# A GNN and mixture-of-experts kernel: new entry order, destinations spread by matmuls, last prior sums added by VectorE, one-hot tables compared from contiguous bfloat16 operands

### Which function is being tuned?

```python
h = x_hat @ W.T + b                       # x_hat = layernorm(x)
deg = segment_sum(1, row)                 # row = src and the loops, col = dst and the loops
norm = rsqrt(deg)[row] * rsqrt(deg)[col]
x = x + relu(segment_sum(norm[:, None] * h[row], col))
x = x + moe_ffn(layernorm(x))             # 16 routed experts, top 4, and 2 shared
```

### Which lines change?

One-hot tables a_src, b_src and a_dst16 are laid out with the edge block innermost and compared between two bfloat16 operands, one of them an index table that ScalarE writes once. The destinations of all edges are spread over the partitions by matmuls and copied out by ScalarE, in place of a broadcast DMA. W is loaded third, summed, biased and transposed ahead of super-block 0, and kept in place of wg_n. The degree roots of super-block 1 go by ScalarE and DVE. In super-block 2 DVE adds the prior sums to the PSUM sums (`total`), in place of identity matmuls and ScalarE copies. The s matmuls stand behind all sums, and the fetch ahead of parts of the layer-norm terms. The diff, cut to its core:

```diff
-        b_src = sb("b_src", [128, NB, T], BF16, early)
-        a_src = sb("a_src", [128, NB, P], BF16, early)
-        a_dst16 = sb("a_dst16", [128, NB, P], BF16, early)
+        b_src = sb("b_src", [128, T, NB], BF16, early)
+        a_src = sb("a_src", [128, P, NB], BF16, early)
+        a_dst16 = sb("a_dst16", [128, P, NB], BF16, early)
...
         idx_rows = sb("idx_rows", [NB, 2, P], I32, early)
...
-        quot = sb("quot", [128, 2, NB], F32, early)
...
         quot_r = sb("quot_r", [128, 2, NB], F32, early)
...
-        dst_bc = sb("dst_bc", [128, NE], I32, early)
+        dst_bc = sb("dst_bc", [128, NE], F32, early)
...
+        with ExitStack() as as_first:
+            wide_iota = sb("wide_iota", [128, P, NB], BF16, as_first)
...
-        SUM_CHUNKS = (((0, 3), (3, 6)), ((0, 3), (3, 6)), ((0, 4), (4, 7), (7, 8)))
...
+        SUM_CHUNKS = (((0, 3), (3, 5), (5, 6)), ((0, 2), (2, 4), (4, 6)), ((0, 3), (3, 6), (6, 8)))
...
-        DEG_COL, S_COL, GATE_COL = 128, NS * T, (NS + 1) * T
-        W_BANK = [0, 1, 2, 3]
+        DEG_COL, S_COL, GATE_COL, S_BANK, GATE_BANK = 128, 0, 0, 1, 2
+        W_BANK = [0, 1, 0, 1]
+        BC_BANK = [0, 1, 0, 1, 5]
...
-            sp.dma_start(dst_bc[0:P, :], dst.rearrange("(a e) -> a e", a=1).to_broadcast((P, NE))).then_inc(bc_in, 16)
+            sp.dma_start(wn[:, :, :], gnn_w.rearrange("(c p) i -> p c i", p=128)).then_inc(wn_in, 16)
+            sp.dma_start(gb[:, :], gnn_b.rearrange("(c p) -> p c", p=128), allow_slow_non_contiguous=True).then_inc(wn_in, 16)
...
-            for b in range(SUPER[0][1]):
-                sp.wait_ge(xe_in[b], 16)
-            sp.dma_start(wn[:, :, :], gnn_w.rearrange("(c p) i -> p c i", p=128)).then_inc(w_in, 16)
...
-                    sp.wait_ge(sum_ready, start + b_end)
+                    if s < NS - 1:
+                        sp.wait_ge(sum_ready, start + b_end)
+                    else:
+                        sp.wait_ge(total_ready, b_end)
...
-                for c in range(KC):
-                    load_w1(c)
+                load_w1(0)
+                load_w1(1)
                 write_sums(1)
+                load_w1(2)
+                load_w1(3)
...
                 load(1)
+                write_sums(2)
                 load(2)
                 sp.wait_ge(main_free, 1)
                 sp.dma_start(w2_n[:, 0:MC, :], re_w2.rearrange("(m a) f d -> (a f) m d", m=MC)).then_inc(w2_in, 16)
                 for row in (0, SH0):
                     sp.dma_start(w2_n[row:row + SF, MC, :], se_w2.rearrange("j f d -> (j f) d")).then_inc(w2_in, 16)
-                write_sums(2)
...
-            edge_rstd(1)
...
             gp.tensor_tensor(dis_src[0:P, :], deg_src[0:P, :], neg_half[0:P, :], ALU.pow).then_inc(dis_src_ready, 1)
+            edge_rstd(2)
             gp.memset(sums_a[0:P, :, :], 0.0).then_inc(a_cleared, 1)
-            edge_rstd(2)
             gather_prior(2)
...
+                pool.wait_ge(table_in, TABLE_IN[2])
                 clear_rows(1)
-                pool.wait_ge(s_ready, 4)
-                ln1(0)
-                ln1(1)
+                ln1_slope(0)
                 pool.wait_ge(rows_ready, 2)
                 pool.wait_ge(table_in, TABLE_IN[NS])
                 fetch(0)
+                ln1_shift(0)
                 fetch(1)
+                ln1(1)
...
-            sc.activation(sums_b[0:P, :, :].rearrange("p i d -> p (i d)"),
-                          zero4[0:P, 0:1].to_broadcast((P, KB * D)), ACT.Copy).then_inc(b_cleared, 1)
+            act.wait_ge(copied, 1)
+            sc.activation(wide_iota[0:P, :, :], row_iota_f[0:P, 0:P].unsqueeze(2).to_broadcast((P, P, NB)), ACT.Copy).then_inc(wide_ready, 1)
+
+            def spread_out(n):
+                act.wait_ge(bc_turned, n + 1)
+                sc.activation(dst_bc[0:P, n * GN:(n + 1) * GN], ps[0:P, BC_BANK[n], 0:GN], ACT.Copy).then_inc(bc_ready, 1)
+
+            def w_sums(c):
+                act.wait_ge(wn_in, 32)
+                sc.activation(wn[:, c, :], wn[:, c, :], ACT.Copy, accum_out=w_sum[:, c:c + 1]).then_inc(wsum_ready, 1)
+
+            def root(s):
+                act.wait_ge(e_var, 2 * s + 2)
+                sc.activation(e_sc[0:P, 4, slice(*SUPER[s])], e_sc[0:P, 3, slice(*SUPER[s])], ACT.Sqrt).then_inc(e_root, 1)
+
+            for n in range(2):
+                spread_out(n)
             for n in range(5):
                 turn_evacuate(n, AT_BANK[n])
+            w_sums(0)
+            w_sums(1)
             act.wait_ge(hot_ready, 3)
-            sc.activation(a_dst[0:P, :, :], a_dst16[0:P, :, :], ACT.Copy).then_inc(a_dst_ready, 1)
+            sc.activation(a_dst[0:P, :, :], a_dst16[0:P, :, :].rearrange("p q b -> p b q"), ACT.Copy).then_inc(a_dst_ready, 1)
+            for n in range(2, 5):
+                spread_out(n)
             for n in range(5, 10):
                 turn_evacuate(n, AT_BANK[n])
+            w_sums(2)
+            w_sums(3)
             act.wait_ge(inv_ready, 1)
             sc.activation(dis_root[0:P, :], inv_deg[0:P, :], ACT.Sqrt).then_inc(dis_rooted, 1)
-            act.wait_ge(e_var, 2)
-            sc.activation(e_sc[0:P, 4, 0:6], e_sc[0:P, 3, 0:6], ACT.Sqrt).then_inc(e_root, 1)
-            for b in range(*SUPER[0]):
-                scaled_high(b)
-            for i in range(3):
-                sum_out(0, i)
-            act.wait_ge(w_in, 80)
-            for c in range(KC):
-                op = sc.activation(wn[:, c, :], wn[:, c, :], ACT.Copy, accum_out=w_sum[:, c:c + 1])
-                if c < 3:
-                    sum_out(0, 3 + c)
-            op.then_inc(wsum_ready, 1)
-            act.wait_ge(wsum_ready, 3)
+            act.wait_ge(wsum_ready, KC + 2)
             for c in range(KC):
                 sc.activation(wn[:, c, :], wn[:, c, :], ACT.Identity, bias=beta[:, c:c + 1]).then_inc(w_biased, 1)
             for c in range(KC):
                 act.wait_ge(w_turned, c + 1)
-                sc.activation(wg_n[:, c, :], ps[:, W_BANK[c], :], ACT.Copy).then_inc(w_out, 1)
+                sc.activation(wn[:, :, c * 128:(c + 1) * 128], ps[:, W_BANK[c], :].rearrange("p (o q) -> p o q", q=128),
+                              ACT.Copy).then_inc(w_out, 1)
+            root(0)
+            for b in range(*SUPER[0]):
+                scaled_high(b)
+            act.wait_ge(hot_ready, 3)
+            sc.activation(sums_b[0:P, :, :].rearrange("p i d -> p (i d)"),
+                          zero4[0:P, 0:1].to_broadcast((P, KB * D)), ACT.Copy).then_inc(b_cleared, 1)
...
+            root(1)
+            sum_out(0, 5)
             for b in range(*SUPER[1]):
                 normalise(b)
...
             def first():
-                scale1(0)
                 act.wait_ge(w1_in, 16 * 2 * KC)
                 act.wait_ge(gate_in, 1)
                 act.wait_ge(s_summed, 1)
                 sc.activation(w1_hi[:, :, :, :], w1_n[:, :, :, :], ACT.Copy).then_inc(w_hi, 1)
+                scale1(0)
...
-            hot(a_src[0:P], quot, 0, P).then_inc(hot_ready, 1)
+            def hot16(out_ap, value, a, width):
+                return v.tensor_tensor(out_ap, value[0:P, a, :].unsqueeze(1).to_broadcast((P, width, NB)), wide_iota[0:P, 0:width, :],
+                                       ALU.is_equal)
+
+            dve.wait_ge(wide_ready, 1)
+            hot16(a_src[0:P], quot, 0, P).then_inc(hot_ready, 1)
             dve.wait_ge(node_ready, 6)
-            hot(b_src[0:P], rest, 0, T).then_inc(hot_ready, 1)
-            hot(a_dst16[0:P], quot, 1, P).then_inc(hot_ready, 1)
+            hot16(b_src[0:P], rest, 0, T).then_inc(hot_ready, 1)
+            hot16(a_dst16[0:P], quot, 1, P).then_inc(hot_ready, 1)
...
+            dve.wait_ge(wsum_ready, KC + 1)
+            v.tensor_scalar(beta[:, :], w_sum[:, :], 1.0 / D, None, ALU.mult).then_inc(wsum_ready, 1)
             edge_stats(*SUPER[0])
             edge_var(0)
-            edge_inverse()
+            edge_inverse(0)
...
-                deg_pick(n)
             edge_stats(*SUPER[1])
             edge_var(1)
+            edge_inverse(1)
+            deg_pick(2)
+            edge_refine(1)
+            edge_bias(1)
+            deg_pick(3)
             prior_pick(1)
...
-            v.tensor_tensor(w_sum[:, :], gb[:, :], w_sum[:, :], ALU.subtract).then_inc(wsum_ready, 1)
-            dve.wait_ge(wsum_ready, 2)
-            v.tensor_scalar(beta[:, :], w_sum[:, :], 1.0 / D, None, ALU.mult).then_inc(wsum_ready, 1)
-            edge_bias(1)
             dve.wait_ge(at_turned, 10)
...
             edge_newest(1)
-            dve.wait_ge(dis_src_ready, 1)
-            v.tensor_tensor(b_norm[0:P], b_dst[0:P], dis_src[0:P, :].unsqueeze(2).to_broadcast((P, NB, T)), ALU.mult).then_inc(b_norm_ready, 1)
-            edge_bias(2)
-            prior_pick(2)
-            for i in range(8):
-                edge_same_row(2, i)
-                edge_lo(12 + i)
...
             v.tensor_tensor(dis2x2[0:P, :], dis2[0:P, :], dis2[0:P, :], ALU.add).then_inc(s_ready, 1)
```

(187 more changed lines are left out.)

66 lines of the change are left out of this document (28 added, 38 removed).

### Where does the old version spend its time?

The page is one execution under the profiler, slowest core; times in us unless marked ns, Lnnn a source line. Parts: engine busy times, 40 slices in busy tenths (PEclk is TensorE's granted clock), DMA queues, the critical chain, the costliest instruction groups (busy, mean ns, idle before and its releaser), DMA issues.

```text
span 946.8 us, 12488 instructions
## 1 busy us (share of the span) xinstructions
PE 891.8 (94%) x4012; PEld 720.2 (76%) x4012; DVE 759.0 (80%) x1692; ACT 432.4 (46%) x733; POOL 361.8 (38%) x640
## 2 busy tenths in 40 slices
PE   5789568998999999999999999999999999999998
PEld 5567246876888888888888888888888888888876
DVE  8865758769898898988979888898888988877663
ACT  4556425544445444454444544445444454443431
POOL 8775575444242442424324244242442424110000
PEclk9879869999999999999999999999999999999999
DMA  4965440135453352533525345253352533421302
GB/s 125 244 108 153 155 109 7 29 81 137 86 148 108 82 152 68 145 104 85 152 68 149 89 99 151 68 150 89 98 152 66 151 94 92 105 60 58 88 11 77
DMA packets 74652, 99.23 MB, mean 105 GB/s; under 512 B 43831, under 2 KB 43831, under 8 KB 69587
## 3 DMA queue, kind: packets, MB, share of 16 engines
q1 hardware_dynamic: 49051, 89.01, 35.7%
q0 software_dynamic: 25536, 9.42, 5.1%
HBM read 54.80 MB, written 25.60 MB: 85 GB/s over the span
## 4 chain that ended last, share of the span: by engine, by line
PE 85%; DVE 9%; issue 3%; ACT 1%; SPq 1%; POOL 1%; DMA 0%; DVEq 0%; POOLq 0%; ACTq 0%
PE ps L1650 27%; PE ps L1688 22%; PE ps L1609 22%; PE ps L1681 4%; PE ps L1518 3%; PE ps L1707 2%; PE ps L1526 1%; SPq L390 1%; PE ps L1615 1%; PE ps L1696 1%; DVE z_tile L1166 1%; DVE e_stats L1000 1%; DVE blocks L1178 1%; PE ps L1583 1%; PE ps L1562 0%
## 5 line engine op out<-in xcount | busy, mean ns | idle before, releaser
L529 POOL TENSOR_TENSOR sc<-st 125x4 f32<-125x4 f32 x40 | 9.5, 237 | 357.1 <-DVE st L1157 188.3
L1688 PE MATMUL ps<-w_lo,h_hi 128*125 128x512 f32 x320 | 126.3, 395 | 0.0
L1688 PE MATMUL ps<-w_hi,h_hi 128*125 128x512 f32 x320 | 126.0, 394 | 0.0
L1688 PE MATMUL ps<-w_hi,h_lo 128*125 128x512 f32 x320 | 126.0, 394 | 0.0
L1650 PE MATMUL ps<-xT_hi,w_hi 128*128 128x500 f32 x380 | 108.2, 399 | 4.7 <-issue 3.0
L1225 DVE TENSOR_TENSOR x_tile<-ps,x_tile 125x512 f32<-125x512 f32 x80 | 54.3, 681 | 70.8 <-PE ps L1688 69.0
L555 POOL DMA_INDIRECT u_tile<-edge_sums,table_row x76 | 98.6, 1298 | 28.9 <-issue 21.6
L722 ACT ACTIVATE xn_tile<-x_tile,sc 125x512 f32<-125x512 f32 x80 | 58.7, 805 | 102.7 <-POOL sc L582 92.0
L759 ACT ACTIVATE h_hi<-hid 128x500 fp32r<-128x500 f32 x80 | 48.4, 625 | 122.0 <-DVE hid L1230 122.0
L1650 PE MATMUL ps<-xT_hi,w_lo 128*128 128x500 f32 x380 | 103.3, 394 | 0.0
L1650 PE MATMUL ps<-xT_lo,w_hi 128*128 128x500 f32 x380 | 102.1, 390 | 0.0
(11 more groups left out here) (242 smaller groups left out, 1810.9 us busy)
## 6 DMA issues: line engine op xcount, KB each, us to landing
xn_tile<-blocks SPq DMA_DIRECT2D x304, 64.0 KB, 2.0
x_tile<-in_x SPq DMA_DIRECT2D x20, 896.0 KB
z_tile<-blocks SPq DMA_DIRECT2D x272, 64.0 KB
out<-x_tile SPq DMA_DIRECT2D x19, 896.0 KB
x_tile<-in_x SPq DMA_DIRECT2D x20, 104.0 KB
edge_sums<-sums_a SPq DMA_DIRECT2D x3, 672.0 KB
out<-x_tile SPq DMA_DIRECT2D x19, 104.0 KB
edge_sums<-sums_b SPq DMA_DIRECT2D x2, 672.0 KB
```

Source lines behind the costliest of these rows:

```text
L529: tt(t[0:P, 0, :], stats[0:P, :, 1], stats[0:P, :, 4], ALU.add).then_inc(done, 1)
L1688: op = t.matmul(ps[0:P, ffn2_bank(g, j), :], lhs[:, m, j * P:(j + 1) * P], rhs[:, m, :], start=False, stop=m == MC - 1 and n == 2)
```

### What were the times without the change?

| | |
|---|---|
| time, median of 3 | 947.95 us |
| the profiled execution: time / span | 948.56 / 946.8 us |
| busy over the span: PE, DVE, ACT, POOL | 94%, 80%, 46%, 38% |
| mean share of DMA engines, 30 to 42 us and 42 to 53 us | 0.98, 0.99 |
| one-hot compare a_src, start and length | 6.42, 2.67 us |
| first prior gather of super-block 2, issue | 78.68 us |
| last sum of super-block 2 evacuated, start | 107.76 us |
| first gathered edge sums added to z, start | 126.21 us |
| first matmul with W, start | 131.58 us |

### What happened to the run time?

Run time went up by 0.59%.

The changed kernel takes 954.06 us (median of 4 runs, 953.70 to 954.46) against 948.15 us for the kernel before on the same chip: a ratio of 1.0059, 95% interval 1.0043 to 1.0075. It is slower by 5.9 us, outside the forecast range of 918 to 938 us.

The account below looks back on a forecast made before the run. The main loop was taken as bound by the matmul engine, the entry as a serial chain. Savings of 4.5, 13.0 and about 3 us, together 20.5, less 0.5 for busier DVE, gave 928 us, range 918 to 938.

Parts of the forecast that it names:

- the term that the forecast put at nothing: One-hot compares in the entry, 2.67 us each, may halve, but the W work then ends the wait: nothing counted.
- Super-block 0 comes about 4 us late behind the W work: Entry: ScalarE's copies, W's bias and its transposes now stand ahead of super-block 0, put at about 4 us later.
- Super-block 1 gains 4.5 us: Entry: with W earlier its sums could begin about 10 us sooner; super-block 0's delay and prior gathers leave 4.5 us.
- The s matmuls, last-row and identity matmuls leave the path, 13.0 us: Around super-block 2's sums: s (4.37 us) and last-row (1.71) matmuls leave, identity matmuls (0.91 and 6.02) become DVE adds.
- The fetch comes about 3 us sooner relative to the last sum: End of the entry: the fetch, at 117.52, no longer stands behind the second tile's layer-norm, about 3 us.
- What is saved in the entry passes to the end almost one for one: Entry, a serial chain ending at the first edge-sum addition (126.21 us): its savings should reach the end almost fully.
- The strongest way to slower: Entry: super-block 0 slips 10 us behind W, table writes and gathers slip further, DVE and ScalarE delay first z; about 951 us.
- The chance of 0.03 given to slower: Whole kernel: chance 0.03 for slower, beside 0.95 for faster and 0.02 for within 0.2%.
- the 0.5 taken off for DVE: Entry: 0.5 us taken off the summed 20.5 us because DVE is busier.

### Why was the prediction wrong?

**The main cause, shown.** The changed kernel took 954.06 us against 948.15 before, and one part of the change costs more than that whole difference. The one-hot tables were laid out for the compare, and TensorE reads them. With the block index innermost, each bfloat16 weight load takes a column with a step of 20 elements, and a group of 20 matmuls went from 2.4 us to 4.6 us; ScalarE's copy of one table went from 2.29 to 4.68 us. The three groups cost 6.7 us more, the float32 look-ups and the spreading matmuls behind them stayed at half pace until about 39 us, and the sums of super-block 0 began at 44.99 us instead of 35.20. Why the float32 groups kept the slow pace is open; that they did, and that the old tables end it, is shown. With the old tables and all the rest of the change the kernel took 941.69 us, ratio 0.9936 (0.9913 to 0.9958): faster than before by 0.6%, where the full change is slower by 0.6%. That one part is 12.4 us of the 26 us between the forecast 928 us and the measured 954 us. So the step that failed first is the term that the forecast put at nothing: it counted nothing for the tables, because it looked at DVE, which writes them, and not at the engines that read them.

**"Super-block 0 comes about 4 us late behind the W work": mis-sized.** It came 15.6 us late (first sum at 44.99 us against 29.37); 9.8 us of that went with the old tables, and 5.8 us remained.

**"Super-block 1 gains 4.5 us": mis-sized.** It ended 9.5 us later than before the change (its last sum was evacuated at 82.09 against 72.58), and 2.1 us earlier with the old tables (70.44). There the sums could begin only 2.4 us sooner than before the change, at 50.80 us against 53.16: by the chain of waits they followed DVE, which from 46.5 to 50.1 us looked up degrees, picked the prior rows and built the `same` tables of super-block 1. The forecast had no term for that.

**"The s matmuls, last-row and identity matmuls leave the path, 13.0 us": partly wrong.** With the old tables the sums of super-block 2 ended 10.9 us earlier than before the change (96.84 against 107.76 us), where 4.5 us for super-block 1 and these 13.0 made it 17.5. The piece that failed outright is the 4.37 us of s matmuls, which sum the sources' degree factors per node. They stood where TensorE waits for ScalarE and DVE to split the rows of super-block 2 and build its `same` tables. Put back there, with the old tables, the kernel took 941.03 us against 941.69. TensorE then ended the sums 2.3 us sooner, at a granted clock of 1.00 instead of 0.78 in the 10 us from 80 us on, and the last addition waited for its prior gather instead. The last-row matmuls did not leave the path either: with 1.92 us they stand behind the last sum, ahead of the rows that the fetch needs. A chain of waits names the engine that is busy last; it does not say that another would not have been waited for.

**"The fetch comes about 3 us sooner relative to the last sum": right in kind, and then lost.** In the changed kernel the fetch began 4.8 us after the last sum was taken from PSUM (108.84 to 113.64), before it 9.8 us (107.76 to 117.52). But tile 0's additions waited for DVE, where the low part of W, memsets, statistics and the subtraction for w1_lo stood ahead of them: 16.75 us from the last sum to the first addition, against 18.45 before.

**"What is saved in the entry passes to the end almost one for one": wrong, and it sets the sign.** The changed kernel adds tile 0's edge sums 0.6 us earlier than the old one and is 5.9 us slower. The forecast followed tile 0 and never asked for tile 1. Its gather is issued after tile 0's shift term, one issue is held for 6 us beside an unbroken stretch of DVE, and its own layer-norm terms, which before the change were done ahead of the fetch, stand behind the gather. Behind them DVE first takes tile 2's statistics and tile 0's first residual (3.7 us) and only then adds tile 1's edge sums, 14.6 us after tile 0's, where it was 10.7 before. TensorE waits 3.3 us for it, and then runs three groups of four matmuls with W in 1.9 to 2.05 us each, where they take 1.1 to 1.2 at its fast pace. The same loss is in the kernel with the old tables: it is 12.1 us ahead at tile 0 (114.07 against 126.21), 7.5 us ahead at tile 1's second z transpose (133.96 against 141.41), and its median is 6.7 us ahead (941.69 against 948.35). With the w1_lo subtraction moved out of the way the issues last 1.7 us at most, tile 1 comes 2.2 us sooner, and the kernel took 951.38 us against 954.06.

**The strongest way to slower** was named as super-block 0 slipping by 10 us behind W, with DVE holding up the first z, giving 951 us. The time is near, but that is luck. The slip was 15.6 us and for 9.8 us of it the cause was the tables; tile 0's first addition still came 0.6 us earlier than before. The chance of 0.03 given to slower was far too small for a change that reorders every engine.

**The terms, with the old tables.** Forecast 20 us, measured 6.7. Of the 13.3 missing, 2.4 us are super-block 1 (2.1 gained, not 4.5), 4.2 us super-block 2 (8.8 gained, not 13.0), mostly the s matmuls, 1.3 us the last stretch up to tile 0 (1.2 gained, not 3 less the 0.5 taken off for DVE), and 5.4 us come behind tile 0 (12.1 less 6.7). Of these the profiled executions show 4.7 by tile 1's second z transpose. Their spans differ by 8.2 us at the end (938.6 against 946.8), as the one profiled was the fastest of the four with the old tables, so the last term is uncertain by about 1 us.

**The compares** got faster, which was not what decided the time. They behaved as the Trainium skill says in "VectorE: DVE Perf Modes", section "What auto-detection actually checks": an operation on two tensors does two results a cycle if every tensor is 16-bit with step 1 or -1. The trace agrees, 2.75 us to 1.45 us.

**The held gather issue.** It was 6.05 to 6.07 us long with the w2 load beside it and without it, and the four issues took 1.3 to 1.7 us once DVE's subtraction of two SBUF tensors was gone from there. The Trainium skill, "GPSIMD Engine Reference", section "1. Specifications", lists GpSimd's SBUF interfaces as shared with VectorE and names contention with DVE instructions that have two SBUF inputs; by that rule, this is what the trace shows. The traces say a little more. A 125x4 term of GpSimd that usually takes 0.20 us took 2.18 us before the change and 2.85 us with the subtraction moved, and each time it ended within 0.1 us of the end of that subtraction. The long issue went on through the four additions to z behind the subtraction and ended 1.16 us after the last of them (129.47 against 128.31), about the 1.28 us of a free issue; in the six other kernels with the subtraction in that place the distance was 1.15 to 1.17 us. Why the additions alone, with the subtraction gone, lengthened two issues by only 0.25 and 0.41 us is not shown.

What stays open: whether W ahead of super-block 0 is worth its 5.8 us by itself. The kernel with the old tables and the broadcast DMA put back was meant to help there; it took 953.8 us, because the bias vector's load, behind that DMA, landed at 24.9 us and held ScalarE for 12.4 us. Open as well is what tile 1 would give back if its layer-norm terms stood ahead of its gather, or its addition ahead of tile 2's statistics: no run changed that order.

### What carries over to other kernels?

When a tensor is laid out anew for the engine that writes it, cost it at every engine that reads it: 1.3 us won in each of the two wide compares was paid with 2.2 us in each of three matmul groups and 2.4 us in a copy. Before a matmul is counted as taken off the path, look at what the other engines do in that slot; if they are full, it was filling a wait and keeping the clock up. And follow an earlier start through the first two or three tiles, since what the first tile gains can be lost in the order of the next one's gather and statistics.

### What did the runs show of the hardware?

- With bfloat16 weights of 125 columns read with a step of 20 elements (40 bytes), groups of 20 matmuls lasted 4.57 to 4.68 us, and 1.9 to 2.5 us with adjacent columns. The first group compares like with like, 4.68 against 2.40 us: in both kernels 16 spreading matmuls ahead of it had taken 3.70 us, the slow pace. The degree matmuls, whose moving operand (80 columns) is strided too, were no slower than those with only the weights strided. ScalarE's copy of 2500 bfloat16 elements with that step took 4.68 us, and 2.29 us without.
- Which pace TensorE is at was not what we had expected. In the changed kernel it had work without a break from 5 to 38 us, and its float32 look-ups lasted 2.75 us for 12 pieces to the end of that, 1.4 to 1.5 us in the same form later; the ratio is that of the two levels of the clock, 1.2 and 2.4 GHz. With the old tables the fast pace came, for a first time, during the contiguous bfloat16 groups (the 16 spreading matmuls behind them took 2.00 us instead of 3.70), was gone in the group behind a wait of 1.16 us for ScalarE, and was back by 23 us. Seven added 128x128 float32 matmuls at the start changed nothing. In the changed kernel the pace rose during the W transposes. The stride is not needed for the slow pace: with the old tables and the broadcast DMA, the float32 groups behind a wait of 9.27 us ran at 2.73 to 2.76 us for 12 pieces until 38 us too. What separates the kernels is left open.
- The granted clock reads 1.00 from 4 to 48 us in the changed kernel and from 4 to 30 us in the kernel before, beside durations of one form that differ by two. The Trainium skill, "TensorE: Matmul & The Clock Gate", warns in its Part 1, under "Seeing it yourself", that such clock events have been unreliable on this chip; here too the durations, not the column, tell the pace in that stretch. From the column's first fall on, the two agree where they were compared. With the old tables it reads 0.50 from 17 to 22 us, where 12 look-up pieces take 2.81 us, and 1.00 from 23 us, where they take 1.49. In the changed kernel it reads 0.66 from 140 to 150 us, where groups last 1.9 us instead of 1.1.
